# Attention prologue: heads laid out by index first, 8 KB stack rows over two queues, four projections made between row scores

### What is the reference?

```python
B, T, _ = hidden_states.shape            # 2, 512; HID 256, H 16 heads, D 16
q = (hidden_states @ Wq).reshape(B, T, H, D)
k = (hidden_states @ Wk).reshape(B, T, H, D)
v = (hidden_states @ Wv).reshape(B, T, H, D)
beta = hidden_states @ Wb + bb
q, k = _rope(q, k)
s = einsum('bihd,bjhd->bhij', k, k) * scale
m = max(s, axis=-1)                      # rows, strictly below the diagonal
e = exp(s - m); p = e / sum(e)
L = p * beta.transpose(0, 2, 1)[..., None]
u = solve_triangular(L + I, v, lower=True)
sc = einsum('bihd,bjhd->bhij', q, k) * scale     # causal
attn = softmax(sc)
o = einsum('bhij,bhjd->bihd', attn, u).reshape(B, T, HID)
return o @ Wo
```

### Which lines change?

Columns of Wq and Wk (and the rotation constants) are reordered, so that in a unit's 128 rows the index within a head comes first and the head second. The DRAM tensor of parts gets a block for each unit and part, so that one stack row (8 heads of 512 tokens in bf16) is 8 KB in one piece. The B stack takes its parts in runs of three, two and one: three DMAs instead of six. Unit 0's k stack is loaded from ScalarE's queue while SyncE's loads B. Projections 4 to 7 are made behind row scores 3, 6, 9 and 12, and ScalarE copies each from PSUM to SBUF (`held`); VectorE rotates them after all maxima. The projection of beta's strengths moves behind row scores 1. Projection 3 uses the PSUM banks of projection 2. The first turn of maxima moves ahead of row scores 10. Exponentials 5 and 7 of unit 0 wait for the rotation of projections 4 and 5, as they write where these are held.

```diff
-PART_A = (0, 0, 1, 1, 0, 2)
-PART_B = (0, 1, 0, 1, 2, 0)
+RUNS_A = tuple((s, p, 1) for s, p in enumerate((0, 0, 0, 1, 1, 2)))
+RUNS_B = ((0, 0, 3), (3, 0, 2), (5, 0, 1))
...
-            scr = nc.dram_tensor("split_heads", [2, 3, D, N], BF16, kind="Internal").ap()
+            scr = nc.dram_tensor("split_heads", [2, UNITS, 3, P, T], BF16, kind="Internal").ap()
...
             def load_stack(q, u, c):
-                hg, b = unit(u)
-                x, order = {"k": (0, PART_A), "B": (0, PART_B), "q": (1, PART_A)}[c]
-                for s, part in enumerate(order):
-                    q.dma_start(stk[c][HD * s:HD * (s + 1), u % 2],
-                                scr[x, part, hg * P:(hg + 1) * P, b * T:(b + 1) * T]
-                                .rearrange("(h d) n -> d h n", d=HD)).then_inc((s_stq if c == "q" else s_stk)[u % 2], 16)
+                done = (s_stq if c == "q" else s_stk)[u % 2]
+                for s, part, n in RUNS_B if c == "B" else RUNS_A:
+                    to = stk[c][HD * s:HD * (s + n), u % 2].rearrange("p h n -> p (h n)")
+                    of = scr[int(c == "q"), u, part:part + n].rearrange("t (d h) n -> (t d) (h n)", h=GH)
+                    q.dma_start(to, of).then_inc(done, 16)
...
+            AO_flat = AO[:].rearrange("p t d -> p (t d)")
+            held = {4: EE[:, 0, 5, 0:2 * T], 5: EE[:, 0, 7, 0:2 * T], 6: AO_flat[:, 0:2 * T], 7: AO_flat[:, 2 * T:4 * T]}
...
-                if w in (0, 3):
+                if w == 0:
                     return scores[:, 0, 0:T], scores[:, 0, 512:512 + T]
-                if w in (1, 4):
+                if w == 1:
                     return scores[:, 1, 0:T], scores[:, 1, 512:512 + T]
                 return misc[:, 0, :], misc[:, 1, :]
...
                         if w >= 3:
-                            pe.wait_ge(s_rf, {3: 1, 4: 2, 5: 3, 6: 6, 7: 7}[w])
+                            pe.wait_ge(s_rf, w)
...
-                    for w in range(5):
+                    for w in range(4):
                         project(w)
...
-                    project(5)
-                    pe.wait_ge(s_rf, 5)
...
-                    pe.wait_ge(s_stk[0], 16 * 12)
+                    pe.wait_ge(s_stk[0], 16 * 9)
                     for m in range(16):
...
+                        if m == 10:
+                            turn_maxima(0, 0)
+                            pe.wait_ge(s_mr, 1)
                         row_scores(0, m, m % 2)
-                    turn_maxima(0, 0)
+                        if m == 1:
+                            strengths()
+                        if m == 3:
+                            pe.wait_ge(s_vc, 1)
+                        if m in (3, 6, 9, 12):
+                            project(m // 3 + 3)
+                    key_scores(0, [0])
                     turn_maxima(0, 1)
                     pe.wait_ge(s_mr, 2)
-                    key_scores(0, [0, 1])
-                    project(6)
-                    key_scores(0, [2, 3, 4])
-                    project(7)
-                    key_scores(0, [5, 6, 7])
+                    key_scores(0, range(1, GH))
...
                     def rotate_and_split(w):
-                        dve.wait_ge(s_pj, w + 1)
                         a0, a1 = ropes[:, 0, :], ropes[:, 1, :]
-                        straight, swapped = projected(w)
+                        if w in held:
+                            dve.wait_ge(s_rf, w + 1)
+                            straight, swapped = held[w][:, 0:T], held[w][:, T:2 * T]
+                        else:
+                            dve.wait_ge(s_pj, w + 1)
+                            straight, swapped = projected(w)
...
                     for m in range(16):
                         maxima(0, m, m % 2)
-                    for w in range(5, 8):
+                    dve.wait_ge(s_vc, 1)
+                    bcol = VB[:, :, D:D + H]
+                    link(nc.vector.tensor_tensor(bcol, bcol, bb[:].unsqueeze(1).to_broadcast([P, NT, H]), ALU.add))
+                    for w in range(4, 8):
                         rotate_and_split(w)
...
                     act_transposes(act, 0)
+                    act.wait_ge(s_pw[0], 16)
+                    load_stack(act, 0, "k")
                     act.wait_ge(s_v, 1)
...
                         act.wait_ge(s_sc, k + 1)
+                        if u == 0 and c == 0 and h in (5, 7):
+                            act.wait_ge(s_parts, 5 if h == 5 else 6)
...
+                    def hold(w):
+                        act.wait_ge(s_pj, w + 1)
+                        nc.scalar.copy(held[w], misc[:].rearrange("p b n -> p (b n)")).then_inc(s_rf, 1)
+
+                    hold(4)
+                    hold(5)
                     rows(0, 0)
+                    hold(6)
+                    hold(7)
                     rows(0, 1)
...
                     sp.wait_ge(s_pw[0], 16)
-                    load_stack(sp, 0, "k")
+                    load_stack(sp, 0, "B")
                     store_parts(sp, 1)
-                    load_stack(sp, 0, "B")
                     sp.wait_ge(s_pw[1], 16)
                     load_stack(sp, 0, "q")
```

More of the change, by code:

```diff
@@ L250, in store_parts @@
             def store_parts(q, w):
-                c, (hg, b) = w % 2, unit(w // 2)
                 q.wait_ge(s_parts, w + 1)
-                q.dma_start(scr[c, :, hg * P:(hg + 1) * P, b * T:(b + 1) * T].rearrange("t p n -> p t n"),
-                            parts[:, w]).then_inc(s_pw[w % 2], 16)
+                q.dma_start(scr[w % 2, w // 2].rearrange("t p n -> p t n"), parts[:, w]).then_inc(s_pw[w % 2], 16)
             def load_stack(q, u, c):
-                hg, b = unit(u)
-                x, order = {"k": (0, PART_A), "B": (0, PART_B), "q": (1, PART_A)}[c]
-                for s, part in enumerate(order):
-                    q.dma_start(stk[c][HD * s:HD * (s + 1), u % 2],
-                                scr[x, part, hg * P:(hg + 1) * P, b * T:(b + 1) * T]
-                                .rearrange("(h d) n -> d h n", d=HD)).then_inc((s_stq if c == "q" else s_stk)[u % 2], 16)
+                done = (s_stq if c == "q" else s_stk)[u % 2]
[3 more added lines that the diff above has]
+                    q.dma_start(to, of).then_inc(done, 16)
             def load_stacks(q, u):
@@ L296, in project, with strengths @@
                         ins.then_inc(s_pj, 1)
-                    for w in range(5):
+                    for w in range(4):
                         project(w)
[L300 to L306, removed]
-                    project(5)
-                    pe.wait_ge(s_rf, 5)
+                    def strengths():
+                        pe.wait_ge(s_rf, 4)
+                        for t in range(NT):
+                            for k in range(KT):
+                                ins = nc.tensor.matmul(misc[:, 0, t * H:(t + 1) * H], xnT[:, k, t * P:(t + 1) * P],
+                                                       wvb[:, k, D:D + H], start=(k == 0), stop=(k == KT - 1))
+                        ins.then_inc(s_v, 1)
                     pe.wait_ge(s_ones, 1)
@@ L323, in turn_maxima @@
                         pe.wait_ge(s_nms, 2 * u + c + 1)
-                        pe.wait_ge(s_fd, 16 * u + (9 if u and not c else 16))
+                        pe.wait_ge(s_fd, 16 * u + (16 if c else 9))
                         nc.tensor.transpose(scores[0:96, c, WIDE:WIDE + 64].bitcast(BF16),
@@ L489, in stacks_loaded @@
                     def stacks_loaded(u):
-                        pe.wait_ge(s_stk[u % 2], 16 * 12 * (u // 2 + 1))
+                        pe.wait_ge(s_stk[u % 2], 16 * 9 * (u // 2 + 1))
                         pe.wait_ge(s_stq[u % 2], 16 * 6 * (u // 2 + 1))
-                    pe.wait_ge(s_stk[0], 16 * 12)
+                    pe.wait_ge(s_stk[0], 16 * 9)
                     for m in range(16):
@@ L590, in rotate_and_split @@
                         link(ins)
-                        nc.vector.sem_inc(s_rf, 1)
+                        if w not in held:
+                            nc.vector.sem_inc(s_rf, 1)
                         link(nc.vector.tensor_tensor(a0, a0, a1, ALU.add))
@@ L598, in rotate_and_split @@
                         nc.vector.sem_inc(s_parts, 1)
-                    for w in range(5):
+                    for w in range(4):
                         rotate_and_split(w)
-                    dve.wait_ge(s_vc, 1)
-                    bcol = VB[:, :, D:D + H]
-                    link(nc.vector.tensor_tensor(bcol, bcol, bb[:].unsqueeze(1).to_broadcast([P, NT, H]), ALU.add))
                     def maxima(u, m, slot):
@@ L949, in _ @@
                     load_stacks(sp, 1)
-                    store_parts(sp, 4)
                     maxima_to_stack(0, 0)
                     maxima_to_stack(0, 1)
-                    for w in range(5, 8):
+                    for w in range(4, 8):
                         store_parts(sp, w)
@@ L1748, in shape_constants @@
```

(5 more changed lines are left out.)

### What did one profiled run look like?

One profiled execution on the slowest core, in us unless ns is written; L12 is line 12 of the kernel. 1 busy time (PEld: TensorE's weight loads), 2 busy tenths in 40 slices (PEclk: granted clock), 3 DMA queues, 4 the chain that ended last, 5 costly groups with the idle time before them and its releaser, 6 DMA issues. The chain is left out here.

```text
span 1157.2 us, 16770 instructions
## 1 busy us (share of the span) xinstructions
PE 779.7 (67%) x6078; PEld 550.0 (48%) x6079; DVE 553.8 (48%) x1556; ACT 299.6 (26%) x494; POOL 220.6 (19%) x241
## 2 busy tenths in 40 slices
PE   5866498778769776774045799999005550899980
PEld 2433364355437436443034699999002240466650
DVE  4878873985587384205601233333336552133332
ACT  1024314442542344131011244444003210111110
POOL 4002102011110201000677000002577005000005
PEclk9879566785866775577566899999656765899995
DMA  3940005222240720004953888887233001111113
GB/s 132 161 73 28 1 2 175 31 26 61 116 56 3 284 113 17 31 1 141 419 198 131 287 293 286 293 288 246 90 100 96 7 0 68 41 46 45 45 36 109
DMA packets 71264, 132.53 MB, mean 115 GB/s; under 512 B 11424, under 2 KB 35360, under 8 KB 70176
## 3 DMA queue, kind: packets, MB, share of 16 engines
q1 hardware_dynamic: 59168, 96.92, 28.5%
q0 software_dynamic: 7680, 20.98, 5.5%
q10 hardware_dynamic: 4352, 13.77, 3.1%
HBM read 77.18 MB, written 54.26 MB: 114 GB/s over the span
## 5 line engine op out<-in xcount | busy, mean ns | idle before, releaser
L609 DVE TENSOR_REDUCE block_maxima<-scores 128x10 f32<-128x1280 f32 x64 | 93.6, 1489 | 27.6 <-PE scores L338 26.9
L1082 PE MATMUL scores<-wgu,zero 128*128 128x192 f32 x512 | 101.8, 345 | 2.8 <-DMA wd<-in_wd 2.8
L802 ACT ACTIVATE E<-scores 128x1280 f32<-128x1280 f32 x64 | 77.5, 1236 | 100.4 <-PE scores L354 55.2
L1183 DVE TENSOR_TENSOR val<-sel,scores 128x192 f32<-128x192 f32 x64 | 22.7, 354 | 149.9 <-ACT sel L1225 149.9
L1082 PEld LDWEIGHTS scores<-wgu,zero 128*128 128x128 f32 x512 | 88.9, 204 | 3.2 <-DMA wd<-in_wd 3.2
L1566 PE MATMUL scores<-w,xgT 128*128 x184 | 88.8, 607 | 0.5 <-issue 0.5
L1239 POOL DMA_INDIRECT expert_rows<-xn_moe,scatter_slots x64 | 62.6, 978 | 133.2 <-DVE gather_slots L1159 114.0
L1075 PE MATMUL misc<-cf,xg 128*128 128x128 f32 x256 | 42.2, 290 | 65.4 <-DMA xg<-expert_rows 65.4
L902 POOL TENSOR_SCALAR_AFFINE_SELECT E<-E 128x256 f32<-128x256 f32 x64 | 27.1, 448 | 249.2 <-ACT E L802 249.2
L1216 ACT COPY zero<-misc 128x512 f32<-128x512 f32 x64 | 37.5, 586 | 136.2 <-PE misc L1075 136.2
L1075 PEld LDWEIGHTS misc<-cf,xg 128*128 128x128 f32 x256 | 33.6, 149 | 74.0 <-DMA xg<-expert_rows 36.6
(11 more groups left out here) (229 smaller groups left out, 1562.4 us busy)
## 6 DMA issues: line engine op xcount, KB each, us to landing
expert_rows<-zero SPq DMA_DIRECT2D x32, 512.0 KB, 6.3
xg<-expert_rows SPq DMA_DIRECT2D x64, 256.0 KB, 3.4
expert_outputs<-xnT SPq DMA_DIRECT2D x64, 256.0 KB, 2.9
wgu<-in_wgu SPq DMA_DIRECT2D x32, 384.0 KB, 3.6
w<-in_w ACTq DMA_DIRECT2D x8, 1024.0 KB, 16.9
wd<-in_wd SPq DMA_DIRECT2D x32, 192.0 KB, 3.8
w<-in_w ACTq DMA_DIRECT2D x8, 512.0 KB, 19.1
split_heads<-E SPq DMA_DIRECT2D x8, 384.0 KB, 4.2
```

Source lines behind the costliest of these rows:

```text
L609: nc.vector.tensor_reduce(bm[:, c, h, :], scores[:, slot, 0:WIDE].rearrange("p (a n) -> p a n", n=P), AX.X, ALU.max).then_inc(s_fd, 1)
L802: nc.scalar.activation(Eu(u)[:, h, :], scores[:, k % 2, 0:WIDE], ACT.Exp, scale=SCALE).then_inc(s_fa, 1)
L1082: ins = nc.tensor.matmul(scores[:, j % 2, t * 2 * F0:(t + 1) * 2 * F0], xgT[:, j % 2, k, t * P:(t + 1) * P], wgu[:, j // GE, j % GE, k, :] ...
```

### How long did it take before?

| what | value |
|---|---|
| time, median of 3 runs | 1156.85 us (1154.74 to 1160.41) |
| the profiled execution's own time | 1158.95 us |
| its span in the profile | 1157.2 us |
| busy, TensorE / VectorE / ScalarE / GpSimd | 779.7 / 553.8 / 299.6 / 220.6 us |
| mean DMA rate over the span | 115 GB/s |
| packets under 2 KB | 35360 of 71264 |
| DMA share and rate, 46 to 72 us | 0.92, 142 GB/s |
| stack load of unit 0 or 1, issue to landing | 5.7 / 7.1 / 8.8 us (min / median / max) |

### What was predicted before the run?

VectorE's chain to the first inversion was taken as the bound: 6.3 us gained before the maxima, 10 us idle between them, 3 us for slow projections and 2 us off the tail gave inversion near 106, 1157 us, range 1150 to 1166.

### Faster or slower?

Slower: a run takes 1.4% more time than it did.

| | before | changed kernel |
|---|---|---|
| median of 10 runs | 1158.63 us (1154.63 to 1173.64) | 1178.76 us (1171.51 to 1181.5) |
| ratio to before | 1 | 1.0138, 95% interval 1.0088 to 1.0189 |
| the profiled execution's own time / its span | 1158.95 / 1157.2 us | 1175.43 / 1173.7 us |
| busy, TensorE / VectorE / ScalarE / GpSimd | 779.7 / 553.8 / 299.6 / 220.6 us | 790.8 / 555.0 / 303.0 / 223.7 us |
| packets under 2 KB | 35360 of 71264 | 25952 of 63008 |

The account below looks back on a forecast made before the run.

Parts of the forecast that it names:

- VectorE's chain sets the time at the start: Before unit 0's inversion: VectorE's rotations, splits and sixteen row maxima set its start, forecast near 106 us, as before.
- what the inversion's start loses reaches the end: Behind the first inversion: later stages follow VectorE's chain, so any gain or loss at its start reaches the end.
- The maxima start 6.3 us earlier, near 40.4 us: Start of unit 0's row maxima: near 40.4 us instead of 46.73, 6.3 us gained, with loads landing sooner.
- the 3.6 that was put into the sum: Fourth projection, after VectorE has read the third near 32.1 us: its matmuls take about 3.6 us at full clock.
- Each of the four projections leaves VectorE about 2.5 us idle, 10 us in all: Between the maxima: 3.65 us of projection plus about 0.9 us of row scores outlast three maxima's 4.2 us.
- Rotations about 18.9 us: Between the maxima and the gather: all four remaining rotations on VectorE, about 18.9 us.
- tail shortened by 2 us: From gather to inversion: 9.9 us loses 2 us, as ScalarE's copies are done early.
- its 95.0 us for the gather without slow projections: Gather of the diagonal blocks: work and idle time from 40.4 us add up to 95.0 us.
- The clock as the way to another end: TensorE's projections: full clock gives 1154 us; two slow ones add 3 us, gather at 98; all at 6.3 us, about 1167.
- Its rival, that TensorE kept busier would hold full clock: TensorE kept busier holds full clock: gather at 95, inversion at 103, time 1154 us; no separate chance given.
- Later loads are hidden already: Stack loads of units after unit 0: already hidden, so no gain was counted for them.

### Why was the prediction wrong?

**The main cause.** The kernel became slower because TensorE's list now holds the beta strengths and four projections between the row scores, while VectorE, whose chain sets when the inversion can start, has nothing else to do. Its waits for row scores rose from 2.3 to 18.6 us and the inversion of the first unit started at 117.90 us instead of 105.66. With the new order alone, under the old layout, the ratio was 1.0155 (1.0082 to 1.0228) and the inversion started at 117.80; with the layout and the loads alone it was 0.9989 (0.9942 to 1.0037) and 106.44. With VectorE held up in the otherwise unchanged kernel, so that the inversion started 12.1 us later, it was 1.0151 (1.0087 to 1.0215), against 1.0138 for the change. So the new order causes the loss, and a start as late as this one is enough to cause a loss of that size. That the late start is all of it is not shown: with the strengths alone moved behind the last row scores the inversion started at 107.15 us and the ratio stayed at 1.0143 (1.0061 to 1.0226), and with the four projections moved as well it started at 105.53 us and the ratio was 1.008 (1.0032 to 1.0128).

**VectorE's chain sets the time at the start, and what the inversion's start loses reaches the end.** Right in direction, as the kernel with nothing but that delay shows. That it comes through one to one is not shown, and what the start regains did not come back in full in the two kernels just named.

**The maxima start 6.3 us earlier, near 40.4 us.** This step failed; they started at 46.58. Three things took the gain. The first projections ended 2.5 us later (9.63 us of matmuls instead of 7.13), which is not the change's doing: the kernel before with nothing but 2.9 us of delay behind the gather had 8.80 us there, that with the layout alone 9.23, those with the strengths or all of the work moved 7.13. The old order hid most of it, since there VectorE had a fifth rotation to make while TensorE caught up: with 8.80 us the maxima started at 47.07. The new one passed it on. Second, the fourth projection now waits for its PSUM banks, as the prediction had it, but after that pause of 3.87 us its eight matmuls took 6.26 us, at a granted clock of 0.59, not the 3.6 that was put into the sum: 2.7 us. The third, made without a pause, took 3.60 at a granted clock of 1.00. And the stack loads did not land soon enough: with the matmuls done, TensorE waited another 3.94 us for the k stack. Most of that passed beside the fourth rotation; VectorE waited 1.09 us. Together that is the 6.2 us that were missing, but for 0.1.

**Each of the four projections leaves VectorE about 2.5 us idle, 10 us in all.** Right: 4.13, 2.53, 1.52 and 2.53 us, 10.7 in all. The first is longer, as its matmuls took 5.05 us and not 3.65.

**The strengths were not in the sum.** The projection of beta's strengths, which the change puts behind row scores 1, is a term that the prediction put at nothing without naming it, and it is the largest one missed. Had row scores 0 and 1 been made while VectorE was still at its fourth rotation of 4.65 us, 4.12 us for the strengths, as in the kernel before, would have passed beside it for the most part (an estimate). They were made only from 44.89 us on, so its 32 small matmuls stood right ahead of row scores 2 and VectorE waited 6.75 us. They took 6.95 us, at a granted clock of 0.50, which is the lower of the two levels (1.2 GHz), against 4.12 us at 0.87 before. With the strengths behind the last row scores that wait was 0.28 us.

**Rotations about 18.9 us, tail shortened by 2 us.** Right: the four rotations took 19.4 us (90.57 to 110.0), and from gather to inversion 7.77 us instead of 9.9.

**The sum.** From its 95.0 us for the gather without slow projections, the late maxima (6.2), the strengths (6.8), the longer gaps (0.7) and rotations (0.5) make 109.2 of the 110.1 us measured. The terms that it names give 91.9; the other 3.1 are the short steps behind each eight maxima, 1.45 us twice in the trace of the changed kernel.

**The clock as the way to another end.** The prediction let two projections run at a lower clock, for 3 us, and took 1167 us as the time with all of them slow. By its own figures two cost 5.4 us (6.33 less 3.65, twice). The two slow ones were there (6.26 and 5.05 us, 4.1 us more than at full clock), but the missed terms put the gather at 110.1 us, not 98. Its rival, that TensorE kept busier would hold full clock, did not come: the granted clock was 0.50 from 44.9 us, behind the wait of 3.94 us, to 57.6 us. The Trainium skill, "TensorE: Matmul & The Clock Gate", section "What's actually happening", says that the throttled level is the default and that activity releases it. The trace agrees: eight matmuls of one form took 3.60 us just ahead of the pause of 3.87 us and 6.26 us just behind it, and 3.65 us at a granted clock of 1.00 from 65.8 us on, when TensorE had had no pause over 0.8 us since 44.9 us.

**Later loads are hidden already.** Right as far as it can be measured: the layout alone gave 0.9989 (0.9942 to 1.0037).

**What stays open.** How much of the loss arises behind the first inversion. With all projections and the strengths moved behind the row scores, the inversion started at 105.53 us, as before, and the kernel was still slower, ratio 1.008 (1.0032 to 1.0128). In single traces the stretch from the inversion of unit 1 to its first solve, with the same instructions, takes either 68.8 to 68.9 us or 74.3 to 75.1 us. The granted clock differs with it (0.72 against 0.59 in the kernel before and the changed one). The long form stood in three of four traces with TensorE's old order and in three of four with the new one, and executions of the kernel before alone ran from 1151.62 to 1175.49 us; so the form isn't made by the change. Whether the change makes it more frequent can't be said from one trace of each kernel. Nor is it shown what sets which form comes, as clock and length were only seen together. A kernel with the inversion 2.9 us later, 1.0039 (0.9995 to 1.0082), doesn't decide it. Another possible cause for the 0.8% that remain, ScalarE's copies of the projections and its exponentials' wait for two of the rotations, both still there with everything moved behind the row scores, was not tried apart.

### What carries over to other kernels?

Work that moves into a list between two steps of a producer costs the consumer its full length less the buffers' slack, so put it where the consumer has other work: in the old order VectorE had rotations to do while TensorE projected and waited 7.7 us for the two late projections, in the new order it had none and waited 17.5 us between the maxima (both of single traces). Follow every item that moves, small ones too; 32 matmuls of 16 columns cost VectorE more here (6.75 us) than any single projection (4.13 us at most). And in a sum, give the first matmuls behind a pause the slow rate that a trace shows for such a place. Before reading a cause into one trace's later stages, compare it with a trace of an unchanged kernel that ran as long.

### What did the runs show of the hardware?

Runs of 8 KB instead of 1 KB and a second queue hardly made the stack loads faster: at a DMA share of 0.92 from 46 to 72 us the rate was 152 GB/s, against 142 with 1 KB runs. Between the first B or k load issued (31.10 and 30.73 us) and the first row scores lay 13.8 us with the new loads and 14.8 us with the old ones in the new order. DMA issues, 28 to 46 us, of the kernel before and of the changed one (KB each, median us to landing):

```profile
stack_k<-split_heads SPq DMA_DIRECT2D x6, 128.0 KB, 4.4
stack_B<-split_heads SPq DMA_DIRECT2D x6, 128.0 KB, 7.4
```

```profile
stack_k<-split_heads ACTq DMA_DIRECT2D x6, 128.0 KB, 10.1
stack_B<-split_heads SPq DMA_DIRECT2D x1, 384.0 KB, 6.7
...
stack_B<-split_heads SPq DMA_DIRECT2D x1, 256.0 KB, 8.6
stack_B<-split_heads SPq DMA_DIRECT2D x1, 128.0 KB, 9.2
```

Issued side by side with the B loads, the k loads took 10.1 us to land; issued ahead of them on one queue, 4.4. The last B load took 9.2 us against a median of 7.4, so the second queue added no rate that these rows show; the length of a row changed with it. The Trainium skill, "DMA: Bandwidth & Descriptors", section "Issuing engines are not separate DMA queues", says that DMAs issued by different engines run on the same 16 DMA engines and interleave, so that only time on the sequencer is saved; these rows agree.

The 32 matmuls of 16 columns took 4.12 us in the kernel before (granted clock 0.87), 6.95 us in the changed one (0.50), where TensorE had idled for 3.94 us before the row scores ahead of them, and 3.70 us in the kernel with everything moved behind the row scores (1.00).
